# Two transformer blocks on eight cores: row 0's chain placed first ahead of the attention loop, and a rearranged tail

## The chip, the cores and the metric

The kernel runs on the 8 cores of one Trainium2 chip. Each core takes 2 of the 16 batch rows and works alone. The metric is the device time of the slowest core in microseconds, as the median of several executions.

## The reference, cut to what matters

x is (16, 256, 128). Two blocks follow each other, each with two sublayers, every one of which has the form

```
h = layernorm(x) * (1 + scale) + shift
x = x + gate * sublayer(h)
```

with scale, shift and gate from `silu(c) @ wmod`, where a gate is kept at least 0.25 away from zero.

```
SCAN    g = sigmoid(h @ Wg + bg);  s = (1-g)*s + g*h over the 256 positions;  y = s @ Wout.T + bout
CHOOSE  logits = (h @ m1) @ m2 + mb, 8 groups of 64; in each group the first largest is picked
        y = (relu(h @ w1) at the 8 picked units) @ w2 + b2
ATTEND  16 heads of 64, rotary positions, causal softmax, y = heads @ wo.T
GELU    y = gelu((h @ U1) @ V1 + b1) @ U2 @ V2 + b2
```

## The kernel before, in words

Each core has row 0 and row 1, two tiles of 128 positions each (`ROWS = 2`, `NT = 2`). Every engine has its own list of instructions, written out by hand, and runs it in that order; semaphores tie the lists together. A step may therefore be delayed by what it needs or by what stands ahead of it on its own engine.

The sublayers SCAN and CHOOSE are run for both rows interleaved. CHOOSE is, for a row r: `to_d_major` (transposes of the normalised x), modulation to `hT`, logits (row 1 in two steps, `reduce_h`, a copy `hm` by ScalarE, `find_logits_1`), `find_top` and `find_hits` on VectorE, `turn_hits` (transposes on TensorE), `hits_out` (copy by ScalarE), `find_first` on TensorE, `first_out` (ScalarE, gives `picked`), `find_hidden` (products with w1), `pick_hidden` (VectorE, gives `hid`), `feed_out` (product with w2), then `apply_gate`, `add_step` and `next_stats` on VectorE and a root on GpSimd. `low_rank` multiplies U1 by V1 and U2 by V2; ScalarE copies the results to `uv1` and `uv2`. `gate_products` give the gates of later sublayers.

ATTEND runs over 16 units of two heads each (`UNITS = 16`, 8 of row 0, then 8 of row 1). For a unit u: `project(u)` (queries and keys), `rotate_swap` and `rotate_cos` (VectorE), `times_sine` and `add_turned` (GpSimd; unit 0 VectorE), `scores(u)`, `row_max` per head (VectorE), `exps` per head (ScalarE, gives `probs` and the sums), `invert(u)` (VectorE, widened inverse sums in `inv_wide`), `turn(u)` (6 transposes of probs and 2 of `inv_wide`), `turned_to_sbuf` per head (ScalarE copies a 128x512 bank), `weigh(u)` (product with the values), `scale_heads(u)` (VectorE), `project_out(u)` (added up in bank 7). The first values of row 0 are made by `first_v(0)` and `first_v(1)` and copied by `first_v_out` ahead of the loop, the others in slots of the loop. Units 0 and 1 are projected and scored ahead of the loop; in the loop TensorE's order for unit u is

```python
turn(u)
project(u + AHEAD)
scores(u + 2)
weigh(u)
fill_slot(u)
project_out(u - 1)
```

GELU for row 0 is started in the last units. Behind the loop come `turn` and `weigh` of the last two units, `project_out`, `up(0)` (products with uv1), `gelus` on ScalarE, `down(0)` (products with the gated uv2), and the same for row 1, whose x is complete only when the last unit is: add, statistics, root on GpSimd, normalise, `to_d_major(GELU, 1)`, modulate, `up(1)`, gelus, `down(1)`, add, store. In `down` the products of chunk c = 0 to 3 and tile j are added up in a bank (`DOWN_Y`).

Of the kernel before, what the change touches and what calls it, by code (L numbers as in the profile page):

```python
# [15 lines left out]
P = 128  # L16
# [15 lines left out]
FIRST_V_BANKS = (6, 3)  # L32
# [10 lines left out]
DOWN_Y = (6, 5)  # L43
# [12 lines left out]
def program(nc, a, out):  # L56
    ctx = ExitStack()
    with ctx:
# [3 lines left out]
        def sem(name):  # L62
            return ctx.enter_context(nc.semaphore(name))
# [142 lines left out]
        def nth(name, sublayer):  # L206
            return COUNTED[name].index(sublayer) + 1
# [9 lines left out]
            sem(f"attend_{n}") for n in ("qk_ps", "swapped", "turned_cos", "turned_sin", "added_by_dve", "added_by_pool"))  # L217
        oT_ps, oT_out, y_add = (sem(f"attend_{n}") for n in ("oT_ps", "oT", "y_add"))
# [49 lines left out]
        def _(sp):  # L268
# [23 lines left out]
            for r in range(ROWS):  # L292
                sp.wait_ge(each["x"][r], nth("x", GELU))
                sp.dma_start(out[:, r * NT:(r + 1) * NT, :], row_tiles(r)).then_inc(s_out, 16)
            sp.wait_ge(s_out, 16 * ROWS)
# [9 lines left out]
        def _(dve):  # L305
# [206 lines left out]
            dve.wait_ge(s_attn_c, 32)  # L512
            rotate_swap(0)
            find_hits(1, 1)
# [21 lines left out]
            for u in range(UNITS - 1):  # L536
# [22 lines left out]
                if u == UNITS - 3:  # L559
                    modulate(GELU, 0, bank[0][:, 0:T])  # L560
            scale_heads(UNITS - 2)
# [16 lines left out]
            for r in range(ROWS):  # L578
                add_gated(GELU, r, bank[DOWN_Y[r]][:, 0:T])

# [117 lines left out]
        def _(act):  # L698
# [106 lines left out]
            first_v_out(0)  # L805
            for h in range(2):
                exps(h)
            first_v_out(1)
            for u in range(UNITS):
# [14 lines left out]
                turned_to_sbuf(u, 1)  # L824
# [10 lines left out]
            for r in range(ROWS):  # L835
                gelus(r)

        @block.tensor
        def _(pe):
# [147 lines left out]
            pe.wait_ge(narrow, 1)  # L987
            pe.wait_ge(s_choose_w, 48)
            pe.wait_ge(mod_done, 6)
            find_hidden(0, 0)  # L990
            turn_hits(0, 0, 0)
            pe.wait_ge(gate_copied, 4)
            find_hidden(0, 1)
            turn_hits(0, 1, 5)
            gate_products(ATTEND, 4, 0)
            gate_products(GELU, 4, T)
            pe.wait_ge(narrow, 2)
            find_first(0, (1, 2))
            pe.wait_ge(s_rank_w, 80)
            low_rank(5, 0)  # L1000
# [3 lines left out]
            feed_out(0, 1)  # L1004
            to_d_major(CHOOSE, 1, halves(bank[0]))
# [9 lines left out]
            find_hidden(1, 0)  # L1015
# [8 lines left out]
            def down(r, chunks=range(FC)):  # L1024
                pe.wait_ge(uv2_gate_in, r + 1)
                for c in chunks:
                    pe.wait_ge(L[GELU]["act"][r], c + 1)
                    for j in range(NT):
                        last = pe.matmul(bank[DOWN_Y[r]][:, j * P:(j + 1) * P], hid[:, r, c, j * P:(j + 1) * P],  # L1029
                                         uv2_gated[:, r, c, :], start=(c == 0 and j == 0), stop=(c == FC - 1),  # L1030
                                         skip_group_check=True)
                if c == FC - 1:
                    last.then_inc(each["y"][r], 1)
# [36 lines left out]
            def turn(u):  # L1070
# [9 lines left out]
                if u == UNITS - 1:  # L1080
                    project_out(u - 2)
# [5 lines left out]
            def weigh(u):  # L1087
# [7 lines left out]
                pe.wait_ge(turned_out, 2 * u + 2)  # L1095
# [38 lines left out]
            turn_hits(1, 0, 1)  # L1134
            find_hidden(1, 1)
# [11 lines left out]
            scores(0)  # L1147
            pe.wait_ge(L[CHOOSE]["picked"][1], 2)
            first_v(1)
            project(3)  # L1150
            pe.wait_ge(L[ATTEND]["v"][0], 2)
            scores(1)
            pe.wait_ge(L[CHOOSE]["hid"][1], 2)
            for half in range(2):
                feed_out(1, half)
            for u in range(UNITS - 2):
                turn(u)
                if u + AHEAD < UNITS:
                    project(u + AHEAD)
# [10 lines left out]
            turn(UNITS - 1)  # L1170
            weigh(UNITS - 2)
# [4 lines left out]
            down(0, range(0, 2))  # L1176
            to_d_major(GELU, 1, halves(bank[4]))
            down(0, range(2, FC))
# [69 lines left out]
```

## Time and profile before

| what | us |
|---|---|
| median of the runs | 125.79 (125.51 to 128.32) |
| the profiled execution's own time | 125.64 |
| its span, slowest core (core 4) | 123.8 |
| spans of the other cores | 121.7 to 123.6 |
| granted TensorE clock, all cores | 0.999 to 1.000 |
| TensorE busy in the span | 113.9 (92%) |
| VectorE, ScalarE, GpSimd busy | 86.9, 70.3, 63.8 |

The span runs from a core's first instruction to its last; the time of an execution is some 1.8 us more. All rows are of core 4 and their times are us from its span's start. Engines: PE is TensorE, PEld its weight loads, DVE VectorE, ACT ScalarE, POOL GpSimd, SP the queue that starts transfers. L12 is line 12 of the kernel. A row of instructions in order of time can merge several of a kind (x4): its start is that of the first. An fp32 matmul or transpose is two instructions in these counts. Matmuls overlap, so on TensorE the distance of two starts is what an item takes, not its duration.

### The profile page before, as it was taken

What the parts mean: (1) busy time and instruction counts of PE and PEld (TensorE: products, weight loads), DVE (VectorE), ACT (ScalarE), POOL (GpSimd) and SP (SyncE); (2) the same over time, 40 slices, a digit from 0 to 9 for tenths busy, and PEclk for the clock granted to TensorE, in tenths of its full rate; (3) what the DMA queues carried; (4) which work ended last, traced back from release to release, by engine and by line L of the source; (5) the groups of instructions that cost most, each with busy time, mean ns of one, the idle gap of its engine ahead of it and who ended that gap; (6) DMA issues with size and microseconds to landing.
All of it is one profiled execution on the core that took longest, in us unless ns stands there. A gap on an engine that the chain in (4) does not pass through costs nothing.

```text
span 123.8 us, 2508 instructions; the slowest of 8 cores (121.7 to 123.8 us)
## 1 busy us (share of the span) xinstructions
PE 113.9 (92%) x761; PEld 83.6 (68%) x762; DVE 86.9 (70%) x348; ACT 70.3 (57%) x219; POOL 63.8 (52%) x68
## 2 busy tenths in 40 slices
PE   5998989998999699899999999999999998989891
PEld 1454666764685396676786787687678666678890
DVE  6544878656699969896778669869768796744411
ACT  3224180564135726956955865775695594995350
POOL 4234170352446983788497866498489572000400
DMA  3598999200000000000000000000000000000011
GB/s 77 95 236 151 279 351 330 105 5 0 0 0 0 3 0 5 0 0 5 0 0 5 0 0 0 5 0 3 3 0 0 5 0 0 0 0 8 0 42 42
DMA packets 3741, 5.44 MB, mean 44 GB/s; under 512 B 1134, under 2 KB 2671, under 8 KB 3728
## 3 DMA queue, kind: packets, MB, share of 16 engines
q1 hardware_dynamic: 3086, 5.02, 13.0%
q10 hardware_dynamic: 578, 0.13, 1.7%
q0 software_dynamic: 64, 0.13, 0.5%
q8 instruction: 6, 0.10, 0.3%
q14 instruction: 7, 0.06, 0.1%
HBM read 5.02 MB, written 0.26 MB: 43 GB/s over the span
## 4 chain that ended last, share of the span: by engine, by line
PE 73%; DVE 10%; ACT 5%; DMA 5%; issue 3%; SPq 1%; POOL 1%; DVEq 0%; ACTq 0%
PE bank L1051 10%; PE bank L1099 9%; PE bank L1067 9%; PE bank L1079 7%; PE bank L1037 6%; PE bank L1125 6%; DMA x<-in_x_dram 5%; PE bank L946 3%; PE bank L922 3%; PE bank L1084 3%; PE bank L1029 2%; PE bank L869 2%; PE bank L907 2%; PE bank L917 2%; ACT turned L776 1%
## 5 line engine op out<-in xcount | busy, mean ns | idle before, releaser
L641 POOL TENSOR_TENSOR rope_b<-rope_s,rope_tab 128x512 f32<-128x512 f32 x16 | 20.4, 1273 | 16.5 <-DVE rope_s L460 14.4
L650 POOL TENSOR_TENSOR qk<-rope_a,rope_b 128x512 f32<-128x512 f32 x15 | 19.1, 1276 | 1.2
L588 POOL TENSOR_TENSOR rstd<-var_eps,minus_half 128x2 f32<-128x2 f32 x8 | 5.9, 742 | 25.6 <-DVE var_eps L320 25.5
L776 ACT ACTIVATE turned<-bank 128x512 f32<-128x512 f32 x32 | 17.4, 595 | 2.2 <-PE bank L1084 2.0
L1051 PE MATMUL bank<-hT,w_attn 128*128 128x256 f32 x64 | 16.5, 381 | 0.0
L1067 PE MATMUL bank<-qk 64*128 64x128 f32 (+1 forms) x128 | 14.8, 350 | 1.2 <-ACT val L802 1.2
L785 ACT ACTIVATE probs<-bank,nmax 128x256 f32<-128x256 f32 x32 | 15.4, 481 | 0.0
L481 DVE CUSTOM_DVE_ANT_0 bank<-bank,causal 128x256 f32<-128x256 f32 x32 | 14.9, 466 | 0.0
L1099 PE MATMUL bank<-turned,val 128*64 128x256 f32 (+1 forms) x128 | 13.9, 338 | 0.8 <-ACT turned L776 0.8
L783 ACT ACTIVATE probs<-bank,nmax 128x128 f32<-128x128 f32 x32 | 11.8, 368 | 3.1 <-DVE nmax L481 3.1
L1099 PEld LDWEIGHTS bank<-turned,val 128*64 128x64 f32 x128 | 8.0, 136 | 8.1 <-issue 5.9
L1079 PE MATMUL bank<-ident,probs 128*128 128x128 f32 x96 | 13.1, 273 | 0.0
L1067 PEld LDWEIGHTS bank<-qk 64*128 64x128 f32 x128 | 8.4, 186 | 6.7 <-issue 3.8
L797 ACT ACTIVATE val<-bank 128x256 f32<-128x256 f32 x12 | 4.6, 382 | 14.5 <-PE bank L1037 14.5
L1051 PEld LDWEIGHTS bank<-hT,w_attn 128*128 128x128 f32 x64 | 11.1, 190 | 1.5 <-issue 0.5
L460 DVE STREAM_SHUFFLE rope_s<-bank 128x512 f32<-128x512 f32 x16 | 11.7, 729 | 0.0
L1079 PEld LDWEIGHTS bank<-ident,probs 128*128 128x128 f32 x96 | 11.0, 141 | 0.1
L479 DVE CUSTOM_DVE_ANT_0 bank<-bank,causal 128x128 f32<-128x128 f32 x32 | 9.5, 297 | 2.1 <-PE bank L1067 1.9
L463 DVE TENSOR_TENSOR rope_a<-bank,rope_tab 128x512 f32<-128x512 f32 x16 | 10.8, 674 | 0.0
L1037 PE MATMUL bank<-w_attn,hT 128*128 128x256 f32 (+1 forms) x28 | 10.5, 458 | 0.0
L508 DVE TENSOR_TENSOR oT<-bank,turned 128x256 f32<-128x256 f32 x16 | 6.7, 420 | 2.4 <-PE bank L1099 2.4
L460 DVE LOAD_MASK_SELECT rope_s<-bank x16 | 0.2, 14 | 11.4 <-PE bank L1051 11.2
(119 smaller groups left out, 223.5 us busy)
## 6 DMA issues: line engine op xcount, KB each, us to landing
w_attn<-in_w_attn_dram SPq DMA_DIRECT2D x3, 512.0 KB, 6.8
wmod<-in_wmod_dram SPq DMA_DIRECT2D x4, 192.0 KB, 7.1
w<-in_w_dram SPq DMA_DIRECT2D x2, 256.0 KB, 7.7
rope_tab<-in_rope_dram SPq DMA_DIRECT2D x1, 512.0 KB, 8.0
woT<-in_woT_dram SPq DMA_DIRECT2D x1, 512.0 KB, 9.2
x<-in_x_dram SPq DMA_DIRECT2D x2, 128.0 KB, 4.3
out_dram<-x SPq DMA_DIRECT2D x2, 128.0 KB, 1.7
m_bias<-in_m_bias_dram SPq DMA_DIRECT2D x1, 130.0 KB
```

What stands on the lines that cost most here:

```text
L460: dve.stream_shuffle(rope_s[:, u % 2, :], project_bank(u)[:, :], SWAP).then_inc(swapped, 1)
L481: dve.tensor_tensor_reduce(s[:, P:3 * P], s[:, P:3 * P], causal[:, :], -1.0, FAR, ALU.add, ALU.min, nmax[:, h % 4, 1:2]).then_inc(nmax_don ...
L641: pool.tensor_tensor(rope_b[:, u % 2, :], rope_s[:, u % 2, :], rope_tab[:, 2:4, :].rearrange("p a t -> p (a t)"), ALU.mult)\
L650: pool.tensor_tensor(qk[:, u % QK_DEPTH, :], rope_a[:, u % 2, :], rope_b[:, u % 2, :], ALU.add)\
L776: act.activation(turned[:, h % 4, :], turn_bank(u, side)[:, :], ACT.Copy).then_inc(turned_out, 1)
L783: act.activation(probs[:, h % 4, 0:P], s[:, 0:P], ACT.Exp, bias=nmax[:, h % 4, 0:1], scale=-1.0, accum_out=rsum[:, h % 4, 0:1])
L785: act.activation(probs[:, h % 4, P:3 * P], s[:, P:3 * P], ACT.Exp, bias=nmax[:, h % 4, 1:2], scale=-1.0, accum_out=rsum[:, h % 4, 1:2]).th ...
L1037: return pe.matmul(psum, hT[:, r, tok], w_attn[:, 2, cols], start=True, stop=True)
L1051: last = pe.matmul(project_bank(u)[:, i * T:(i + 1) * T], w_attn[:, i, cols], hT[:, r, :], start=True, stop=True)
L1067: last = pe.matmul(score_bank(h)[:, at], pair[:, queries], pair[:, keys], start=True, stop=True)
L1079: pe.transpose(turn_bank(u, side)[:, cols], probs[:, h % 4, cols], ident[:, :])
L1099: last = pe.matmul(weigh_bank(u)[side, kt * P:T], val[:, t, kt, head * DH:(head + 1) * DH], turned[:, h % 4, 2 * kt * P:(2 + kt) * P], sta ...
```

## The change

It has two parts.

Ahead of the loop:

- TensorE: `turn_hits(0, 0)` goes ahead of `find_hidden(0, 0)`, `turn_hits(0, 1)` ahead of `find_hidden(0, 1)`, `find_first(0)` ahead of the gate products, and `low_rank(5, 0)` behind both halves of `feed_out(0)`. `find_hidden(1, 0)` moves behind `project(0)` and `turn_hits(1, 0)`. `first_v(1)` goes ahead of `scores(0)` and writes bank 4, not 3; the wait for its copy moves behind `scores(1)`. `feed_out(1)` moves from ahead of `turn(0)` to behind it.
- VectorE: `find_hits(1, 1)` ahead of `rotate_swap(0)`.
- ScalarE: `first_v_out(1)` ahead of the first two `exps`.

Behind the loop:

- TensorE: `project_out(13)` moves from the middle of `turn(15)` to behind it, so that the inverse transposes come first; `down(0)` is no longer cut in two by `to_d_major(GELU, 1)` but stands whole ahead of it; `down(1)` adds up its two tiles in two banks and reports each tile by itself.
- VectorE copies the bank of the last head (31), which ScalarE did; the last add of row 1 is made tile by tile.
- Row 1's two tiles are stored by two transfers of 64 KB, the first started by the SP queue, the second by ScalarE's.

```diff
-FIRST_V_BANKS = (6, 3)
+FIRST_V_BANKS = (6, 4)
-DOWN_Y = (6, 5)
+DOWN_Y = ((6, 6), (5, 7))
@@ SP
-            for r in range(ROWS):
-                sp.wait_ge(each["x"][r], nth("x", GELU))
-                sp.dma_start(out[:, r * NT:(r + 1) * NT, :], row_tiles(r)).then_inc(s_out, 16)
-            sp.wait_ge(s_out, 16 * ROWS)
+            sp.wait_ge(each["x"][0], nth("x", GELU))
+            sp.dma_start(out[:, 0:NT, :], row_tiles(0)).then_inc(s_out, 16)
+            sp.wait_ge(each["x"][last_row], nth("x", GELU))
+            sp.dma_start(out[:, TILES - NT:TILES - 1, :], x[:, TILES - NT:TILES - 1, :]).then_inc(s_out, 16)
+            sp.wait_ge(s_out, 16 * (ROWS + 1))
@@ VectorE
+            find_hits(1, 1)
             rotate_swap(0)
-            find_hits(1, 1)
...
+            dve.wait_ge(turned_ps, 2 * UNITS)
+            dve.tensor_copy(turned[:, (2 * UNITS - 1) % 4, :], turn_bank(UNITS - 1, 1)[:, :]).then_inc(last_turned, 1)
             scale_heads(UNITS - 2)
             scale_heads(UNITS - 1)
...
-            for r in range(ROWS):
-                add_gated(GELU, r, bank[DOWN_Y[r]][:, 0:T])
+            add_gated(GELU, 0, bank[DOWN_Y[0][0]][:, 0:T])
+            dve.wait_ge(each["biased"][last_row], nth("biased", GELU))
+            for j in range(NT):
+                i = last_row * NT + j
+                dve.wait_ge(each["y"][last_row], nth("y", GELU) + j)
+                dve.tensor_tensor(x[:, i, :], x[:, i, :], bank[DOWN_Y[last_row][j]][:, j * P:(j + 1) * P], ALU.add)\
+                   .then_inc(each["x"][last_row], 1)
@@ ScalarE
             first_v_out(0)
+            first_v_out(1)
             for h in range(2):
                 exps(h)
-            first_v_out(1)
...
-                turned_to_sbuf(u, 1)
+                if u < UNITS - 1:
+                    turned_to_sbuf(u, 1)
...
+            act.wait_ge(each["x"][last_row], nth("x", GELU) + 1)
+            act.dma_start(out[:, TILES - 1, :], x[:, TILES - 1, :]).then_inc(s_out, 16)
@@ TensorE
+            turn_hits(0, 0, 0)
             pe.wait_ge(s_choose_w, 48)
             pe.wait_ge(mod_done, 6)
             find_hidden(0, 0)
-            turn_hits(0, 0, 0)
+            turn_hits(0, 1, 5)
             pe.wait_ge(gate_copied, 4)
             find_hidden(0, 1)
-            turn_hits(0, 1, 5)
+            pe.wait_ge(narrow, 2)
+            find_first(0, (1, 2))
             gate_products(ATTEND, 4, 0)
             gate_products(GELU, 4, T)
-            pe.wait_ge(narrow, 2)
-            find_first(0, (1, 2))
-            pe.wait_ge(s_rank_w, 80)
-            low_rank(5, 0)
             pe.wait_ge(L[CHOOSE]["picked"][0], 1)
             pe.wait_ge(s_w2, 16)
             feed_out(0, 0)
             feed_out(0, 1)
+            pe.wait_ge(s_rank_w, 80)
+            low_rank(5, 0)
...
             find_logits_1(1)
-            find_hidden(1, 0)
...
                     for j in range(NT):
-                        last = pe.matmul(bank[DOWN_Y[r]][:, j * P:(j + 1) * P], hid[:, r, c, j * P:(j + 1) * P],
-                                         uv2_gated[:, r, c, :], start=(c == 0 and j == 0), stop=(c == FC - 1),
-                                         skip_group_check=True)
-                if c == FC - 1:
-                    last.then_inc(each["y"][r], 1)
+                        last = pe.matmul(bank[DOWN_Y[r][j]][:, j * P:(j + 1) * P], hid[:, r, c, j * P:(j + 1) * P],
+                                         uv2_gated[:, r, c, :], start=(c == 0 and (j == 0 or r == last_row)),
+                                         stop=(c == FC - 1), skip_group_check=True)
+                        if c == FC - 1 and (j == NT - 1 or r == last_row):
+                            last.then_inc(each["y"][r], 1)
...
-                if u == UNITS - 1:
-                    project_out(u - 2)
                 pe.wait_ge(inv_done, u + 1)
...
-                pe.wait_ge(turned_out, 2 * u + 2)
+                pe.wait_ge(turned_out, 2 * u + (1 if u == UNITS - 1 else 2))
+                if u == UNITS - 1:
+                    pe.wait_ge(last_turned, 1)
...
             project(0)
             turn_hits(1, 0, 1)
+            find_hidden(1, 0)
             find_hidden(1, 1)
...
             first_v(0)
-            scores(0)
             pe.wait_ge(L[CHOOSE]["picked"][1], 2)
             first_v(1)
+            scores(0)
             project(3)
+            scores(1)
             pe.wait_ge(L[ATTEND]["v"][0], 2)
-            scores(1)
-            pe.wait_ge(L[CHOOSE]["hid"][1], 2)
-            for half in range(2):
-                feed_out(1, half)
+            pe.wait_ge(L[CHOOSE]["hid"][1], 1)
             for u in range(UNITS - 2):
                 turn(u)
+                if u == 0:
+                    pe.wait_ge(L[CHOOSE]["hid"][1], 2)
+                    for half in range(2):
+                        feed_out(1, half)
...
             turn(UNITS - 1)
+            project_out(UNITS - 3)
             weigh(UNITS - 2)
...
             up(0)
-            down(0, range(0, 2))
+            down(0)
             to_d_major(GELU, 1, halves(bank[4]))
-            down(0, range(2, FC))
             up(1)
             down(1)
```

## Rows read from the trace of the kernel before

**Rows 1.** Two stages: busy us (instructions) per engine, granted clock, DMA.

```profile
core 4: us, PE busy (x) PEld busy (x) DVE busy (x) ACT busy (x) POOL busy (x), PEclk, DMA share, GB/s
38.00:52.00 14.00, 12.22 (x82) 8.32 (x80) 12.36 (x52) 8.93 (x31) 11.17 (x10) 1.00 0.01 2
52.00:100.00 48.00, 48.00 (x371) 36.38 (x370) 37.53 (x168) 33.06 (x120) 34.92 (x29) 1.00 0.01 2
```

**Rows 2.** TensorE's instructions in order: start, us, line, [idle before <- waited for].

```profile
23.73 0.60 PE L937 MATMUL bank<-hitsT,first_bf 128*128 128x256 bf16 x4
...
25.69 2.02 PE L946 MATMUL bank<-w,hid 128*128 128x128 f32 x16 [0.30 <-DVE hid L388]
...
30.14 1.10 PE L917 MATMUL bank<-m_bias,hm 128*128 128x512 f32 x2 [0.56 <-ACT hm L760]
31.18 0.44 PE L869 MATMUL bank<-ident,xn 128*128 128x128 f32 x2
...
38.72 0.93 PE L1067 MATMUL bank<-qk 64*128 64x128 f32 x8
...
42.73 0.93 PE L1067 MATMUL bank<-qk 64*128 64x128 f32 x8 [1.16 <-ACT val L802]
43.58 2.05 PE L946 MATMUL bank<-w,hid 128*128 128x128 f32 x16
45.47 0.82 PE L1079 MATMUL bank<-ident,probs 128*128 128x128 f32 x6
...
46.35 1.03 PE L1051 MATMUL bank<-hT,w_attn 128*128 128x256 f32 x4
...
50.93 0.44 PE L1084 MATMUL bank<-ident,inv_wide 128*128 128x128 f32 x2 [0.62 <-DVE inv_wide L492]
```

**Rows 3.** ScalarE's instructions ahead of the loop, in order of time.

```profile
26.17 0.66 ACT L756 ACTIVATE uv<-bank 128x512 f32<-128x512 f32 x1
27.96 0.56 ACT L737 ACTIVATE hT<-bank,modT 128x256 f32<-128x256 f32 x1 [1.13 <-PE bank L869]
...
37.75 1.09 ACT L733 ACTIVATE picked<-bank 128x512 bf16<-128x512 f32 x2 [0.69 <-PE bank L937]
...
41.19 0.20 ACT L785 ACTIVATION_READ_ACCUMULATOR probs<-bank,nmax 128x1 f32 x1
```

**Rows 4.** VectorE's instructions ahead of the loop, in order of time.

```profile
21.07 0.69 DVE L380 TENSOR_TENSOR hits<-bank,top 128x512 bf16<-128x512 f32 x1
...
39.70 0.30 DVE L479 CUSTOM_DVE_ANT_0 bank<-bank,causal 128x128 f32<-128x128 f32 x1
...
40.92 1.29 DVE L388 SCALAR_TENSOR_TENSOR hid<-bank,picked 128x512 f32<-128x512 f32 x2
...
45.74 0.42 DVE L344 TENSOR_TENSOR step<-bank,gate 128x256 f32<-128x256 f32 x1 [1.01 <-PE bank L946]
...
50.44 0.43 DVE L492 STREAM_SHUFFLE inv_wide<-inv 128x256 f32<-128x256 f32 x1
```

**Rows 5.** The chain that ended last, behind the loop: start, us, what.

```profile
110.52 0.60 ACT turned L776
...
116.29 0.44 PE bank L869 x2
...
119.43 1.80 PE bank L1029 x16
```

**Rows 6.** Instructions behind the loop, TensorE and VectorE, each in order of time.

```profile
111.25 0.87 PE L1099 MATMUL bank<-turned,val 128*64 128x256 f32 x8 [0.36 <-ACT turned L776]
...
114.92 1.05 PE L1029 MATMUL bank<-uv_gated,hid 128*128 128x128 f32 x8
...
117.46 1.97 PE L1021 MATMUL bank<-hT,uv 128*128 128x256 f32 x8
...
108.91 0.44 DVE L492 STREAM_SHUFFLE inv_wide<-inv 128x256 f32<-128x256 f32 x1
...
116.84 0.54 DVE L335 TENSOR_SCALAR hT<-bank,modT 128x256 f32<-128x256 f32 x1 [0.60 <-PE bank L869]
...
121.25 0.42 DVE L571 TENSOR_TENSOR x<-x,bank 128x256 f32<-128x256 f32 x1 [3.17 <-PE bank L1029]
```

**Rows 7.** The SP queue's stores of x (two, 128 KB each).

```profile
out_dram<-x SPq DMA_DIRECT2D x2, 128.0 KB, 1.7
```

More of the change, by code:

```diff
@@ L217, in program @@
             sem(f"attend_{n}") for n in ("qk_ps", "swapped", "turned_cos", "turned_sin", "added_by_dve", "added_by_pool"))
+        last_turned = sem("attend_last_head_turned")
         oT_ps, oT_out, y_add = (sem(f"attend_{n}") for n in ("oT_ps", "oT", "y_add"))
```

## The prediction

> **What bounds the kernel now.** I read the stage table first. TensorE is busy for all of 52 to 100 us, and for 12.22 of the 14 us ahead of it [rows 1]: the attention loop runs at TensorE's own pace, so it hands on whatever delay it is entered with, and the work in it is not changed in amount. The whole change can therefore be priced at two places: by how much the first iterations of the loop are entered later or sooner, and what happens after the last one. Next I followed TensorE's own instructions up to the loop [rows 2], looking only at the idle time in brackets: 0.30 us ahead of feed_out(0), 0.56 ahead of find_logits_1(0), 1.16 ahead of scores(1), 0.62 ahead of the inverse transposes of turn(1). For each of these I took the row of the engine that is waited for [rows 3, 4]. Last I read the chain behind the loop and the rows beside it [rows 5, 6].
>
> **Row 0's part, 20 to 31 us: 0.7 us sooner, and nothing for it.** turn_hits(0, 1) stood behind both halves of find_hidden(0), and find_first(0) followed 1.17 us behind its start, at 23.73 [rows 2]. Its hits are done at 21.07 + 0.69 = 21.76 [rows 4], so in the new order it goes at about 21.83 and find_first(0) at 23.00, 0.73 sooner, and so does feed_out(0): 24.96 for 25.69 [rows 2]. Row 0's x, its statistics and xn for the attention come 0.73 sooner by the same chain, all on VectorE and GpSimd. Who needs them? to_d_major(ATTEND, 0), which stands behind find_logits_1(0) on TensorE, and that waits for hm of row 1, not for anything of row 0. Before, the transpose waited a little for xn: it went at 31.18, while the matmul ahead of it (0.86 us of issue, as its twin has a little later in the chain) had gone by 30.14 + 0.86 = 31.00 [rows 2]. So 0.18 us is all that the sooner xn could give here.
>
> It is lost to the move of low_rank(5, 0). That product stood in a gap (0.30 us of idle still left ahead of feed_out(0)) and its copy by ScalarE, uv1, ran at 26.17, ahead of the modulation at 27.96 [rows 3]. Now it is issued behind feed_out(0), at 26.82 to 27.72; the copy (0.6 us) starts at about 27.93, and the modulation of row 1, for which hm waits, can start only at 28.55, not 27.96. It ends at 28.55 + 0.56 = 29.1; reduce_h, which had stood free at 28.94 behind low_rank(4, 1), goes at 29.2, and find_logits_1(0) at 30.42 for 30.14 [rows 2]. Then the transpose at 31.28 and the second logits at about 31.55 for 31.45. Sum of this part: **+0.10 us**. Bounds: -0.18 (the copy gets in ahead of nothing) to +0.3 (nothing of the shift is absorbed).
>
> **The order from 32.3 to 38 us: nothing.** find_hidden(1, 0) moves behind project(0) and turn_hits(1, 0), and find_hits(1, 1) ahead of rotate_swap(0). TensorE issues the same matmuls without a gap from 31.45 to 38.7 either way, so project(1), turn_hits(1, 1), project(2) and find_first(1) keep their times, and picked(1) is done at 37.75 + 1.09 = 38.84 [rows 3], plus the 0.10. The rotations are hidden: rotate_cos(2) ended ahead of row_max(0) at 39.70 [rows 4], and the hits of row 1, 0.8 us sooner, are not waited for.
>
> **Row 1's values, scores and feed, 38.7 to 47 us: this is where it is decided.** scores(0) went at 38.72 [rows 2]. In the new order the wait for both halves of picked(1) and then first_v(1) stand ahead of it: the wait ends at about 38.94 + 0.1 = 39.07 and first_v(1) issues for 0.86, so scores(0) goes at 39.95, **1.2 us later**. Everything that hangs on it, row_max(0) at 39.70, pick_hidden(1) at 40.92 [rows 4] and exps(0), goes 1.2 us later as well. In return scores(1) is freed of a wait: it stood behind the second copy of the values, which ScalarE made behind both exps and which gave the idle 1.16 [rows 2]. Now it needs the exps of head 0 alone. Those were done with their sum's readout at 41.19 + 0.20 = 41.39 [rows 3], so 1.24 us later at 42.63, and scores(1) goes at about 42.75 for 42.73. Two changes of 1.2 us cancel: **0**.
>
> Then turn(0) comes ahead of feed_out(1). turn(0) is 6 and 2 transposes and took from 45.47 to 46.35, 0.88 us [rows 2]; feed_out(1) goes at 43.6 + 0.88 = 44.5 for 43.58, **0.9 us later**. The reason to look at it is its reader. VectorE stood idle for 1.01 us until feed_out(1) ended and then worked without a gap from 45.74 (apply_gate) over the add, row_max(3), statistics, the gate, rotate(4) and row_max(4) to the inverse of unit 1 at 50.44, and TensorE waited 0.62 us for that at 50.93 [rows 2, 4]. That chain is 45.74 to 50.93 = 5.2 us, all of it queued behind apply_gate(CHOOSE, 1) on one engine, and no instruction of it is moved ahead by the change. It now starts at 45.74 + 0.92 = 46.66. What could be late in its place is earlier: row_max(2), 1.24 later, ends at 45.9. So turn(1)'s inverse transposes go at 50.93 + 0.92 = 51.85, TensorE waits about 1.6 us where it waited 0.62, and the loop starts **+0.9 us** late with nothing behind to absorb it. Bounds: +0.65 (the wait for picked(1), 0.1 to 0.3 us, isn't there) and +1.2 (feed_out(1) is held to the whole delay of scores(0)).
>
> **The tail.** The inverse transposes of the last unit stood behind project_out(13) and issued at 109.71 (by the timeline); their operand is done at 108.91 + 0.44 = 109.35 [rows 6], so now they go at 109.41. VectorE's copy of head 31 (128x512, PSUM to SBUF) isn't in the trace: nearest rows are ScalarE's copy of such a tile, 0.60 [rows 5], and VectorE's 128x512 pick with a PSUM operand, 1.29 for two [rows 4]; I take 0.65. It runs beside ScalarE's copy of head 30, from 109.8 to 110.45, while VectorE had been idle until 110.94, when weigh(14) was done, so it delays nothing. weigh(15) waited 0.36 us for ScalarE [rows 6]; now it follows weigh(14) directly, at 110.87 for 111.25: -0.38 us. The last heads, project_out(15) and row 1's add (113.39) follow: 113.01.
>
> That 0.38 is then lost. Before, down(0) was cut in two: 8 matmuls, 0.89 us, ahead of to_d_major(GELU, 1) and 8 behind it, under VectorE's modulation. Now all 16 (1.80 us, as down(1) has) stand ahead of it: 114.92 - 0.38 + 1.80 = 116.34, where the transpose went at 116.29 [rows 5, 6]. xn, which was ready 0.04 ahead of that, is ready at 116.25 - 0.38 = 115.87, so it is TensorE's own queue that now comes last, and up(1) waits for the modulated h: 116.34 + 0.55 (transposes and wait) + 0.54 (the modulation) = 117.43 for 117.46 [rows 6]. Tail up to up(1): **0** (bounds -0.38, had the cut been left, and +0.1). The last add by tiles: the first tile's matmuls end 0.22 us sooner, its add runs beside the second's matmuls, and the second add is half as long as the 0.42 [rows 6] with a fixed part, about 0.3: **-0.1 us**. The store of 128 KB lands 1.7 us after its issue [rows 7]; two of 64 KB on two queues: between -0.3 and +0.2, I take 0, as both stores of the trace have the same size and nothing parts a fixed delay from the bytes.
> On the split store a page bears too. The Trainium skill (DMA: Bandwidth & Descriptors, Issuing engines are not separate DMA queues) says that transfers started by different engines share the same DMA engines and that a second issuer saves only issue time; no row here shows two stores at once. By that rule the sum stays as it is.
>
> **Sum.** +0.10 + 0 + 0.9 + 0 - 0.1 = +0.9 us on the profiled execution's 125.64 us (its span 123.8 and 1.8 around it) gives 126.5. That execution lies 0.15 under the median of the runs shown, 125.79, whose lowest is 125.51; I keep 126.5.
>
> **Rivals.** (A) The head costs nothing and the tail gives its gain. For it: turn(0) ahead of feed_out(1) fills TensorE while VectorE picks the hidden units, and exps(1) and the rest could run up to 0.25 us better than I have it; the 0.38 of the tail would show if xn, not TensorE, came last. Against it: the 1.01 us of idle on VectorE names feed_out(1) as what is waited for. Time: 125.64 - 0.4 = 125.2 to 125.9. Chance 0.18. (B) Faster by over 2%: 2.5 us would need every wait in rows 2, 0.30 + 0.56 + 1.16 + 0.62 = 2.64, to go, which happens only if the later inverse of unit 1 were off the path: 123.0. Chance 0.02. (C) Slower by over 2%, one mechanism: the wait ahead of turn(1), grown from 0.62 to 1.6 us and preceded by one of about 1 us, lets TensorE's clock fall to 1.2 GHz at the start of the loop. The loop is all TensorE, so each us at the lower level gives back half a us of work: above 1.6 us lost on top of my 0.9 the sum passes 2%, that is from 3.2 us at half rate; with 5 us it is 129.0. Against it: the granted clock is 1.00 in 38 to 52, where waits of 1.16 and 0.62 lie, and in every other stage up to the end [rows 1]. Chance 0.05.
> On that clock, the Trainium skill (TensorE: Matmul & The Clock Gate, Why this matters for your kernels) advises against idle gaps between bursts, since a throttled clock follows them; the trace has gaps of this kind and no fall. By the page's rule the change is in danger only if its gaps join up.
> (D) The row 0 part works as its name says, and the gain reaches the loop: it would be 0.73 less, 125.8, but needs the xn of row 0 to be waited for, and only 0.18 of that is there. It is inside the range of A; chance 0.05. The forecast itself has 0.70.
>
> **How the numbers follow.** Forecast: the two ends of the head (-0.18 + 0.65 and +0.3 + 1.2) with the tail (-0.4 to +0.2) give 125.7 to 127.3. The range reaches on to A and D: 125.2 to 127.3. What is left out is B, C and the edges, under 2 in 10. A change under 2% (2.5 us) is about what a measurement of this kernel can tell from no change: forecast, A and D all lie within it, 0.93; faster 0.02, slower 0.05.
>
> **What would show it.** Right: in the changed kernel find_first(0) some 0.7 us sooner but the logits of row 1 no sooner; scores(0) about 1.2 us later, with a short wait for ScalarE's picked at first_v(1); scores(1) within 0.2 of its old time; VectorE's wait for feed_out(1) ending near 46.7; TensorE waiting some 1.6 us for inv_wide in turn(1), then nothing until the last units; no wait for ScalarE at weigh(15); row 1's last transposes with no idle ahead of them, and up(1) waiting for VectorE. (Times of the slowest core, less its own shift at the start.) Wrong: if VectorE reaches the inverse of unit 1 without having waited for feed_out(1), if the loop has idle time on TensorE beyond its first iteration, or if the granted clock is under 1.0 there.

## The result, and the profile after

The changed kernel takes 127.95 us (median, 126.97 to 128.38), the kernel before 125.65 in the same set of runs: ratio 1.0186, 95% interval 1.0102 to 1.027. The forecast was 126.5 with a range of 125.2 to 127.3, so the sign was right, and the loss of 2.3 us is two and a half times the 0.9 us forecast and outside the range. The kernel is slower; whether by more than 2% the interval leaves open. Medians are of all executions, while ratios and their intervals leave out those far above the fastest of their kernel.

First the page and the list of cores. PEclk is the granted TensorE clock in 40 slices of the span, in tenths (9 is 90% or more).

```profile
span 125.8 us, 2510 instructions; the slowest of 8 cores (122.8 to 125.8 us)
...
PEclk9999999997799999999999999999999999999999
```

```profile
core 0: 124.4 us, clock 1.000
...
core 4: 125.8 us, clock 0.986
core 5: 125.5 us, clock 0.986
core 6: 124.8 us, clock 0.984
```

The page of the kernel before has no PEclk line, as no change of the clock was recorded on its slowest core. Here the clock falls on three cores of eight, in the tenth and eleventh slices on the slowest one. The stages of cores 4, 5 and 0 (the columns of [rows 1]) show how deep and where:

```profile
28.00:34.00 6.00, 5.44 (x18) 2.94 (x17) 2.48 (x6) 1.76 (x4) 2.18 (x3) 0.72 0.00 0
```

```profile
50.00:52.50 2.50, 1.44 (x8) 1.05 (x10) 1.96 (x14) 2.50 (x10) 2.05 (x2) 1.00 0.00 0
52.50:56.00 3.50, 3.50 (x18) 2.05 (x17) 3.05 (x13) 0.88 (x5) 2.71 (x3) 0.51 0.01 2
```

```profile
28.00:34.00 6.00, 5.44 (x28) 3.47 (x28) 3.66 (x11) 2.55 (x6) 2.19 (x3) 1.00 0.00 0
...
52.00:56.00 4.00, 4.00 (x33) 2.92 (x32) 3.46 (x18) 2.67 (x12) 2.82 (x3) 1.00 0.00 0
```

On core 4 (first fence) 28 to 34 us is granted 0.72 and TensorE issues 18 items where core 0 (third) issues 28 in the same busy time. On core 5 the loop runs at half rate, 1.2 GHz, for the 3.4 us from 52.5 on, right behind the wait in turn(1).

**Two losses are therefore mixed in one number**, and they must be parted. The cores also reach find_logits(0) about 2 us apart (at 15.68 us on core 1 of the kernel before, at 17.86 on core 4), so I take each core's time from its own find_logits(0) to the end of its last add: 103.82 to 103.84 on every core of the kernel before. After the change it is

| cores | from find_logits(0) to the last add | fall |
|---|---|---|
| 0, 1, 2, 3, 7 | 105.02 to 105.08 | none |
| 4, 6 | 106.61, 106.65 | from find_logits_1(0) on |
| 5 | 106.64 | from turn(1) on |

So **every core loses 1.22 us, and a fall costs 1.57 us more** where it happens. In each of the four timed executions of the changed kernel the slowest core is one with a fall. All further times are given from find_logits(0), 17.86 on core 4 before and 17.27 on core 0 after, unless they are rows. These are the rows of core 0, TensorE, which answer to [rows 2]. (In such rows an fp32 matmul counts as two instructions, but a transpose as one: the 6 and 2 transposes of a turn are x6 and x2.)

```profile
17.27 1.98 PE L919 MATMUL bank<-m,hT 128*128 128x512 f32 x4 [0.53 <-DVE hT L337]
...
22.41 0.60 PE L949 MATMUL bank<-hitsT,first_bf 128*128 128x256 bf16 x4
...
24.36 2.02 PE L958 MATMUL bank<-w,hid 128*128 128x128 f32 x16 [0.46 <-DVE hid L390]
26.31 1.12 PE L965 MATMUL bank<-v,u1T 32*128 32x512 f32 x2
27.37 0.44 PE L881 MATMUL bank<-ident,xn 128*128 128x128 f32 x2
27.73 1.15 PE L968 MATMUL bank<-v,u2T 32*128 32x128 f32 x8
28.82 0.65 PE L924 MATMUL bank<-hT,m 128*64 128x256 f32 x2
30.02 1.10 PE L929 MATMUL bank<-m_bias,hm 128*128 128x512 f32 x2 [0.56 <-ACT hm L769]
...
39.58 0.93 PE L1078 MATMUL bank<-qk 64*128 64x128 f32 x8
...
42.39 0.93 PE L1078 MATMUL bank<-qk 64*128 64x128 f32 x8 [0.82 <-ACT probs L794]
43.25 0.87 PE L1090 MATMUL bank<-ident,probs 128*128 128x128 f32 x6
...
44.18 1.95 PE L958 MATMUL bank<-w,hid 128*128 128x128 f32 x16
...
51.68 0.44 PE L1093 MATMUL bank<-ident,inv_wide 128*128 128x128 f32 x2 [1.74 <-DVE inv_wide L494]
```

| step | before | after | moved by |
|---|---|---|---|
| find_first(0) | 5.87 | 5.14 | -0.73 |
| find_logits_1(0) | 12.28 | 12.75 | +0.47 |
| scores(0) | 20.86 | 22.31 | +1.45 |
| scores(1) | 24.87 | 25.12 | +0.25 |
| feed_out(1) | 25.72 | 26.91 | +1.19 |
| inverse transposes of turn(1) | 33.07 | 34.41 | +1.34 |

The loop then has no wait, as before, and hands on the 1.34. VectorE on core 0, to be held against [rows 4], and GpSimd beside it:

```profile
46.23 0.42 DVE L346 TENSOR_TENSOR step<-bank,gate 128x256 f32<-128x256 f32 x1 [0.64 <-PE bank L958]
46.69 0.67 DVE L304 TENSOR_TENSOR x<-x,step 128x256 f32<-128x256 f32 x1
47.29 0.29 DVE L481 CUSTOM_DVE_ANT_0 bank<-bank,causal 128x128 f32<-128x128 f32 x1
...
51.18 0.44 DVE L494 STREAM_SHUFFLE inv_wide<-inv 128x256 f32<-128x256 f32 x1
```

```profile
45.81 1.27 POOL L659 TENSOR_TENSOR qk<-rope_a,rope_b 128x512 f32<-128x512 f32 x1
```

The add of x and step takes 0.67 us, where it took 0.42 before. It ends 0.28 us behind GpSimd's add_turned(3). Before, on core 4, GpSimd's add had run from 44.94 for 1.27 us, to 46.21, and VectorE's started at 46.20:

```profile
44.94 1.27 POOL L650 TENSOR_TENSOR qk<-rope_a,rope_b 128x512 f32<-128x512 f32 x1
...
46.20 0.42 DVE L302 TENSOR_TENSOR x<-x,step 128x256 f32<-128x256 f32 x1
```

That is the thread that the experiments pull on. One row speaks already on what kind of instruction is held: apply_gate, the multiplication at 46.23 with one operand in PSUM, lies wholly inside GpSimd's 45.81 to 47.08 and keeps its 0.42 us.

The tail of core 0, TensorE, VectorE and the stores:

```profile
110.16 0.44 PE L1093 MATMUL bank<-ident,inv_wide 128*128 128x128 f32 x2
...
110.98 1.52 PE L1110 MATMUL bank<-turned,val 128*64 128x256 f32 x16
...
117.09 0.38 PE L881 MATMUL bank<-ident,xn 128*128 128x128 f32 x2
118.18 1.99 PE L1032 MATMUL bank<-hT,uv 128*128 128x256 f32 x8 [0.71 <-DVE hT L337]
```

```profile
110.64 0.69 DVE L564 COPY turned<-bank 128x512 f32<-128x512 f32 x1 [0.53 <-PE bank L1093]
...
121.84 0.48 DVE L587 TENSOR_TENSOR x<-x,bank 128x128 f32<-128x128 f32 x2 [3.39 <-PE bank L1040]
```

```profile
out_dram<-x SPq DMA_DIRECT2D x1, 128.0 KB, 1.7
out_dram<-x SPq DMA_DIRECT2D x1, 64.0 KB, 1.7
out_dram<-x ACTq DMA_DIRECT2D x1, 64.0 KB, 1.7
```

### The profile page after: what moved, and what is told of

Same layout as the page of the kernel before. It is cut to its first block, busy times and chain, and to the rows that moved or that the text cites. A ratio compares the mean times of both kernels' runs of the same rounds, so it can differ in the third digit from the quotient of the medians.

```text
span 125.8 us, 2510 instructions; the slowest of 8 cores (122.8 to 125.8 us)
## 1 busy us (share of the span) xinstructions
PE 115.1 (91%) x761; PEld 84.0 (67%) x762; DVE 88.4 (70%) x350; ACT 70.1 (56%) x218; POOL 63.9 (51%) x68
## 4 chain that ended last, share of the span: by engine, by line
PE 82%; DVE 8%; ACT 5%; issue 3%; DVEq 0%; ACTq 0%
PE bank L1062 10%; PE bank L1110 10%; PE bank L1078 9%; PE bank L1090 8%; PE bank L1048 6%; PE bank L1136 6%; PE bank L876 4%; PE bank L1093 3%; PE bank L958 3%; PE bank L1032 3%; PE bank L934 3%; PE bank L929 3%; PE bank L1040 3%; PE bank L881 2%; PE bank L919 2%
## 5 line engine op out<-in xcount | busy, mean ns | idle before, releaser
L785 ACT ACTIVATE turned<-bank 128x512 f32<-128x512 f32 x31 | 16.9, 596 | 1.3 <-PE bank L1093 1.0
L1093 PE MATMUL bank<-ident,inv_wide 128*128 128x128 f32 x32 | 6.2, 276 | 1.7 <-DVE inv_wide L494 1.7
```

The costliest lines, as they stand in the source:

```text
L785: act.activation(turned[:, h % 4, :], turn_bank(u, side)[:, :], ACT.Copy).then_inc(turned_out, 1)
```

## The experiments

The counts of falls are of cores with a granted clock under 0.99, over all executions of a kernel. In the kernel before they are 10 of 480 (60 executions), in the changed one 17 of 32. The other times given are of the one execution of each kernel whose trace was kept.

**1. The tail alone.** The kernel before with all edits of the change behind the loop.

> The kernel before with the change's tail alone. Theory (the whole loss is ahead of the loop: a later start of the loop by 1.33 us on every core, and on some cores a fall of TensorE's clock that costs 1.56 us more; the tail is right as forecast): on each core the time from find_logits(0) to the last add is 103.82 - 0.10 = 103.7 us, no fall of the clock on any core, so 0.1 us under the kernel before, 125.5. Rival (the tail's new copies and stores cost part of the 2.3 us, or the clock falls because of the tail): 0.5 us or more over the kernel before.

125.12 us, ratio 0.9965 (0.9947 to 0.9982); 103.70 to 103.75 on every core; no fall in 96. As the theory has it, the tail gives 0.1 us up to the last add. Behind it the stores give about 0.1 more: a core ends 2.02 to 2.10 us after its last add, where it was 2.16 to 2.23. The timed runs show 0.44 us (0.23 to 0.66 by the interval); what makes the rest stays open.

**2. The head alone.** The kernel before with all edits ahead of the loop.

> The kernel before with the change ahead of the loop alone. Theory: 103.82 + 1.33 = 105.15 us on a core whose clock stays, and some of the eight cores with a fall (106.7), so 2.3 to 2.5 us over the kernel before, as much as the whole change. Rival (the tail has a share): at least 0.5 us less than the whole change.

127.99 us, ratio 1.0187 (1.015 to 1.0223); 105.13 to 105.16 on cores without a fall, 106.60 to 106.73 with one; 23 falls of 48. The whole loss is ahead of the loop.

**3. low_rank(5, 0) back in its place** in the changed kernel.

```diff
+            pe.wait_ge(s_rank_w, 80)
+            low_rank(5, 0)
             pe.wait_ge(L[CHOOSE]["picked"][0], 1)
             pe.wait_ge(s_w2, 16)
             feed_out(0, 0)
             feed_out(0, 1)
-            pe.wait_ge(s_rank_w, 80)
-            low_rank(5, 0)
```

> The whole change, but low_rank(5, 0) issued ahead of feed_out(0) again. Theory (low_rank(5, 0) takes 1.06 us of TensorE's time in the way of row 1, and it leaves TensorE with little but short and narrow work and two waits until find_logits_1(0), where two of the three cores that lost their clock lost it): find_logits_1(0) goes at about 12.05 us after find_logits(0) for 12.75, feed_out(0) at 7.6 for 7.09, the loop starts about 0.6 sooner than in the whole change, an undisturbed core takes 104.4 to 104.5, and no clock falls ahead of find_logits_1(0); a fall behind the wait in turn(1) remains possible, so 125.9 to 127.8. Rival (the fall has nothing to do with that stretch and comes from the later wait alone): cores still lose their clock near find_logits_1(0).

127.29 us, ratio 1.0132 (1.0078 to 1.0186). find_logits_1(0) at 12.10, cores without a fall 104.53 to 104.56: 0.5 us back. In the profiled execution no fall near find_logits_1(0) and one behind turn(1); 10 falls of 48, which is under half the rate of the changed kernel.

**4. feed_out(1) back in front of turn(0)** in the changed kernel.

```diff
-            pe.wait_ge(L[CHOOSE]["hid"][1], 1)
+            pe.wait_ge(L[CHOOSE]["hid"][1], 2)
+            for half in range(2):
+                feed_out(1, half)
             for u in range(UNITS - 2):
                 turn(u)
-                if u == 0:
-                    pe.wait_ge(L[CHOOSE]["hid"][1], 2)
-                    for half in range(2):
-                        feed_out(1, half)
```

> The whole change, but feed_out(1) issued ahead of turn(0) again. Theory (VectorE's chain from feed_out(1) to the inverse of unit 1 sets the start of the loop): apply_gate(CHOOSE, 1) goes at 28.1 us after find_logits(0) for 28.96, the wait for inv_wide in turn(1) is 0.9 us where it was 1.74, an undisturbed core takes 104.2 for 105.05, and the clock can fall near find_logits_1(0) only. Time 125.9 to 127.8. Rival (something else in the chain, such as the scores, is late as well): the loop starts less than 0.4 us sooner.

128.2 us, ratio 1.02 (1.0163 to 1.0236), cores without a fall 105.04 to 105.05, 23 falls of 48: **nothing back, the theory fell.** apply_gate goes at 28.18, as expected, but the add behind it lasts 1.46 us for 0.42 and ends where it ended in the changed kernel, 0.28 us behind GpSimd's add_turned(3). On core 3, which has no fall:

```profile
44.33 1.27 POOL L659 TENSOR_TENSOR qk<-rope_a,rope_b 128x512 f32<-128x512 f32 x1
...
44.42 1.46 DVE L304 TENSOR_TENSOR x<-x,step 128x256 f32<-128x256 f32 x1
```

A new theory: two chains meet at that add, one from feed_out(1), one from scores(0) over row_max(0), rotate_swap(3) and GpSimd, and VectorE's add of two SBUF tiles stands still while GpSimd works on SBUF tiles of its own.

**5. Only feed_out(1) behind turn(0)**, in the kernel before (the edit of experiment 4, turned round, waiting for both halves of hid).

> The kernel before with one edit: feed_out(1) behind turn(0). Theory (two chains meet at add_step(CHOOSE, 1): feed_out(1) over apply_gate, and rotate_swap(3) over GpSimd's add_turned(3), during which VectorE's add of two SBUF tiles stands still; whichever is later sets the start of the loop): here GpSimd's part is not later, so feed_out(1) alone sets it; apply_gate goes at 28.7 us after find_logits(0) for 27.89, the inverse of unit 1 goes on TensorE at 33.9 for 33.08, an undisturbed core takes 104.6 for 103.82. Rival (feed_out(1)'s place never mattered, as the fourth experiment alone would say): 103.8.

126.94 us, ratio 1.0124 (1.0009 to 1.0239); 104.64 to 104.68 on every core, the apply_gate at 28.71, one fall of 32. As expected: +0.83 us on each core. (The timed runs differ by more; experiment 6 shows why that can be.)

**6. Only the values ahead of the scores**, in the kernel before.

```diff
-FIRST_V_BANKS = (6, 3)
+FIRST_V_BANKS = (6, 4)
...
-            scores(0)
             pe.wait_ge(L[CHOOSE]["picked"][1], 2)
             first_v(1)
+            scores(0)
             project(3)
+            scores(1)
             pe.wait_ge(L[ATTEND]["v"][0], 2)
-            scores(1)
```

with `first_v_out(1)` ahead of the exps.

> The kernel before with one edit: first_v(1) and its copy ahead of scores(0) and the exps, in bank 4. feed_out(1) stays ahead of turn(0). Theory of the two chains: scores(0) goes 1.2 us later, and with it row_max(0), rotate_swap(3) and GpSimd's add_turned(3), which now ends at 29.6 for 28.35; VectorE's add_step starts at 28.4 and is held until then, about 1.4 us long for 0.43; the inverse of unit 1 goes at 34.2 for 33.08 and an undisturbed core takes 104.9. Rival (my forecast's chain from feed_out(1) alone): scores(1) and feed_out(1) keep their times, so 103.8 to 103.9.

127.59 us, ratio 1.0123 (1.0071 to 1.0176); 104.90 to 104.95 on every core. GpSimd and VectorE on core 1:

```profile
45.20 1.27 POOL L650 TENSOR_TENSOR qk<-rope_a,rope_b 128x512 f32<-128x512 f32 x1
...
45.30 1.45 DVE L302 TENSOR_TENSOR x<-x,step 128x256 f32<-128x256 f32 x1
```

feed_out(1) is where it was, and still every core loses 1.08 us: the add starts 0.10 behind GpSimd's and ends 0.28 behind its end. Each of experiments 5 and 6 costs about what the two cost together, since they are two chains to one point: 0.83 and 1.08 alone, 1.04 together. There are 8 falls of 80.

The timed runs of this experiment differ by more, about 1.5 us by the ratio. A third thing enters there: a core can come late to find_logits(0). In the profiled execution core 4 reaches it at 18.87 us, the others at 15.48 to 16.90, and from there on it loses no more than they do. At the start of core 4 the same TensorE items last nearly twice as long as on core 0, as at the lower level of the clock, though the profile gives a granted clock of 1.00 there. Core 4, then core 0:

```profile
7.59 1.06 PE L864 MATMUL bank<-filler 128*128 128x512 bf16 x2
...
11.18 1.91 PE L966 MATMUL bank<-m_bias,m1T 128*128 128x512 f32 x2
```

```profile
6.16 0.59 PE L864 MATMUL bank<-filler 128*128 128x512 bf16 x2
...
8.30 1.02 PE L966 MATMUL bank<-m_bias,m1T 128*128 128x512 f32 x2
```

The kernel before has the same on its core 4 (1.06 us for the first of these rows), so it is not the edit's doing. The times from find_logits(0) leave it out, and so do the counts of falls.

**7. Only row 0's order**, in the kernel before: the edits from `turn_hits(0, 0, 0)` to `low_rank(5, 0)`.

> The kernel before with one edit: the new order of row 0's hits, find_first(0), the gate products, feed_out(0) and low_rank(5, 0). Theory (part of the loss is a fall of TensorE's clock, and this order brings it on near find_logits_1(0)): feed_out(0) goes at 7.09 us after find_logits(0) for 7.83, but find_logits_1(0) at 12.75 for 12.29; an undisturbed core takes about 104.1, and some cores have a fall near find_logits_1(0) that costs 1.6 more, so the slowest core and the time are 1.2 to 1.9 us over the kernel before. Rival (the falls need the long wait in turn(1)): no core falls, 0.2 to 0.3 us over the kernel before.

127.19 us, ratio 1.0103 (1.0011 to 1.0195); cores without a fall 104.12 to 104.14; 14 falls of 32, with a fall 105.64 to 105.82. The edit is worth +0.30 us by its order, and alone it has nearly as many falls as the whole change, though the wait in turn(1) is the old one.

**8. Fillers in the waits** of the changed kernel, 11 products of constants that nobody reads.

```diff
+            keep_warm(5, 2)
             pe.wait_ge(L[CHOOSE]["picked"][0], 1)
...
+            keep_warm(3, 2)
             find_logits_1(0)
...
+            keep_warm(3, 3)
             scores(1)
...
+                if u == 1:
+                    pe.wait_ge(swapped, 5)
+                    pe.wait_ge(turned_cos, 5)
+                    keep_warm(0, 4)
                 pe.wait_ge(inv_done, u + 1)
```

> The whole change with eleven products of constants that nobody reads, put in TensorE's waits: 2 ahead of feed_out(0), 2 ahead of find_logits_1(0), 3 ahead of scores(1), 4 ahead of the inverse transposes of turn(1). Theory (the waits make the clock fall, and the fall costs 1.56 us on a core that has it): no core falls, each core takes 105.0 to 105.1 as the undisturbed ones of the whole change, and the time is 1.2 us over the kernel before, 1.1 us under the whole change. Rival (the falls come from elsewhere, as power or the neighbours' load): as many falls as in the whole change, 2.3 us over the kernel before.

126.9 us, ratio 1.0107 (1.0052 to 1.0162), 1.05 us under the changed kernel's median in its own runs; 104.96 to 105.02 on every core; 4 falls of 80 where there were 17 of 32. So filling the waits takes most of the falls away and costs nothing in order. That the idle time alone brings them on isn't shown, as the products also make the light work around the waits heavier.

**9. row_max(3) ahead of the add**, in the kernel of experiment 6.

```diff
-            add_step(dve, CHOOSE, 1)
             row_max(3)
+            add_step(dve, CHOOSE, 1)
```

> The sixth experiment (first_v(1) ahead of scores(0) in the kernel before) with row_max(3) ahead of add_step(CHOOSE, 1) on VectorE. Theory (VectorE's add of two SBUF tiles stands still while GpSimd's add_turned(3) runs, row_max with its PSUM tile does not): row_max(3) goes at 28.4 us after find_logits(0) and takes its 0.73, add_step starts at about 29.0, ends at 29.8, the inverse of unit 1 goes 0.45 sooner, and a core takes 104.45 for 104.90. Rival (the add waits for a semaphore or for something that row_max needs too): row_max(3) is held instead, and the core takes 104.9.

126.23 us, ratio 1.01 (1.0028 to 1.0173); 104.43 to 104.46 on every core, 0.47 us back, no fall in 32. Core 0:

```profile
45.62 0.29 DVE L479 CUSTOM_DVE_ANT_0 bank<-bank,causal 128x128 f32<-128x128 f32 x1
45.64 1.27 POOL L650 TENSOR_TENSOR qk<-rope_a,rope_b 128x512 f32<-128x512 f32 x1
...
46.20 0.99 DVE L302 TENSOR_TENSOR x<-x,step 128x256 f32<-128x256 f32 x1
```

row_max keeps its duration beside GpSimd (a PSUM tile in and out, one SBUF operand), the add does not. With apply_gate in the changed kernel, an instruction of the add's own kind and size that keeps its 0.42 us with an operand in PSUM, this points to where the operands lie and not to a missing semaphore or the type of instruction.

**10. The tail with down(0) cut again**, in the kernel of experiment 1.

```diff
-            down(0)
+            down(0, range(0, 2))
             to_d_major(GELU, 1, halves(bank[4]))
+            down(0, range(2, FC))
```

> The kernel before with the change's tail, but down(0) cut in two around to_d_major(GELU, 1) as before. Theory (0.38 us that the last inverse transposes gain is lost in the uncut down(0)): the transposes go 0.38 us sooner than in the kernel before, a core takes 103.82 - 0.38 - 0.10 = 103.35 us, the time is 0.45 to 0.5 under the kernel before. Rival (another wait, such as the gelus, takes it): 103.7 as with the change's tail.

103.35 to 103.37 on every core: 0.47 under the kernel before, 0.36 of it by the cut (103.36 for experiment 1's 103.72); one fall of 96. 124.97 us for 125.47, ratio 0.9992 (0.9958 to 1.0026): what all eight cores show is too small for the timed runs.

**11. invert(1) earlier**, on top of 10.

```diff
-            find_gate(ATTEND)
             for u in range(UNITS - 1):
...
+                if u == 0:
+                    invert(1)
                 if u + 2 < UNITS:
                     row_max(2 * u + 4)
                 if u == UNITS - 3:
                     row_max(2 * u + 5)
-                invert(u + 1)
+                if u > 0:
+                    invert(u + 1)
                 if u < UNITS - 3:
                     row_max(2 * u + 5)
+                if u == 0:
+                    find_gate(ATTEND)
```

> The kernel of the experiment before this one, with VectorE's invert(1) ahead of row_max(4) and find_gate(ATTEND) behind row_max(5). Theory (the inverse of unit 1 is what the start of the loop waits for, 0.62 us): that wait goes, up to 0.46 us of it kept, as ScalarE's copy for weigh(1) comes last next; a core takes 102.9 us, the time is 0.9 under the kernel before. Rival (row_max(4), pushed back, delays the exps and takes it all back): 103.3.

102.98 to 103.01 on every core, 0.37 less, 3 falls of 96; 124.41 us, ratio 0.9943 (0.9902 to 0.9983).

**12. Row 0's order with low_rank(5, 0) ahead of feed_out(0)**, on top of 11.

> The same, with the change's order of row 0's hits and find_first(0), but low_rank(5, 0) ahead of feed_out(0). Theory: find_logits_1(0) goes at 12.10 us after find_logits(0) for 12.29, as in the third experiment, and the loop starts 0.1 to 0.2 sooner; a core takes 102.75 us and no clock falls. Rival (scores(0) and what hangs on it come last, and they don't move by it; or shorter work ahead of the wait brings on falls of the clock): 102.9 or more.

102.78 to 102.80 on every core, 124.28 us, **ratio 0.9923 (0.9893 to 0.9952)**, no fall in 56: this version beats both kernels, the one before by 1.0 us on each core. Its order of row 0 is that of experiment 7, which had 14 falls of 32, but for the place of low_rank(5, 0). TensorE at the start of its loop, core 5:

```profile
42.43 0.93 PE L1083 MATMUL bank<-qk 64*128 64x128 f32 x8 [1.16 <-ACT val L815]
...
49.86 0.38 PE L1098 MATMUL bank<-ident,inv_wide 128*128 128x128 f32 x2
50.07 1.03 PE L1067 MATMUL bank<-hT,w_attn 128*128 128x256 f32 x4
51.38 0.93 PE L1083 MATMUL bank<-qk 64*128 64x128 f32 x8 [0.28 <-ACT probs L798]
```

The wait for inv_wide is gone; of its 0.62 us 0.28 came back at scores(3), which waits for the exps that the later row_max(4) puts off. I had expected the copy for weigh(1) to be what comes last next; that was wrong.

## Why the prediction was wrong

**The bound was right, and so was the tail up to its last add.** The loop hands on its start. On a core without a fall the transposes of to_d_major(GELU, 1) stand 0.04 us later relative to the loop, up(1) waits for VectorE alone, the last head's copy took 0.69 for the 0.65 taken, weigh(15) follows without a wait (x16 in one row), the whole is worth -0.11 for -0.1 (experiment 1). The split store, taken as 0, gave about 0.1 us more there: a store of 64 KB landed 1.6 us after its issue, one of 128 KB 1.7. By the rule of the Trainium skill (DMA: Bandwidth & Descriptors, Issuing engines are not separate DMA queues) the second queue would save issue time only; no run here has both stores on one queue, so none shows it.

**Row 0: the gain was lost, but not as put.** find_first(0) came 0.73 sooner as forecast, find_logits_1(0) 0.47 later for 0.28. I had let ScalarE's copy uv1 come last. By the rows it was TensorE itself: feed_out(0), low_rank(5, 0), the transposes, low_rank(4, 1) and reduce_h follow one another from 24.36 to 28.82 without a wait, and low_rank(5, 0) holds it 27.37 - 26.31 = 1.06 us, not the 0.90 taken. Term: +0.10 forecast, +0.30 measured (experiment 7).

**The step that failed in the sum** is "turn(0) comes ahead of feed_out(1)": that chain, 5.2 us from apply_gate to the inverse, was taken as the only one, and of the delay of scores(0) I wrote that two changes of 1.2 us cancel. They cancel for scores(1): it moved by 0.25, no more than the 0.30 that row 0's order alone gives it (experiment 7). They don't for what else hangs on scores(0): VectorE's order carries the 1.45 us over row_max(0), the hidden units and rotate_swap(3) to GpSimd's add_turned(3), and that holds VectorE's next add of two SBUF tiles. I checked row_max(2) as what could be late next, on VectorE alone; the thing that was late was on another engine and had no semaphore to VectorE at all, so no row of waits would name it. In the kernel before the two met within 0.01 us (46.21 and 46.20), which a reader of the timeline could have seen. Term: +0.9 forecast, +1.04 measured (1.34 - 0.30). That the size came out near is luck, as the mechanism was half of it: without the edit I blamed, nothing changes (experiment 4). With both terms the order costs 1.22 us, which the range would have held; what took the time out of it is the clock.

**The main miss is rival C**, the fall of TensorE's clock, given 0.05 and nothing in the sum. I argued it away by "the granted clock is 1.00 in 38 to 52, where waits of 1.16 and 0.62 lie". It was also put at one place only, the start of the loop. There it did happen, on core 5, and a granted clock under 1.0 in the loop was one of my signs of being wrong. But in the kept traces of the kernels with low_rank(5, 0) behind feed_out(0) (the changed one, experiments 2, 4 and 7) 12 of 16 falls begin 12.3 to 12.9 us after find_logits(0), around find_logits_1(0), and two at turn(1). The wait of 0.56 us ahead of find_logits_1(0) is unchanged. What is new is what stands ahead of it: behind feed_out(0) TensorE has, from 26.31 to 30.02 in the rows above, nothing but products with 32 rows of weights, transposes and reduce_h with its 64 columns, and then the wait, while before low_rank(5, 0) stood ahead of feed_out(0).

That place decides most of the falls. The four kernels with low_rank(5, 0) behind feed_out(0) and nothing in the waits have 77 of 160; with it ahead again there are 10 of 48 (experiment 3) and none of 56 (experiment 12); with the waits filled 4 of 80 (experiment 8). The price per us was right: 3.4 us at half rate cost 1.57 us. The metric is the slowest of eight cores, so one fallen core is enough: 1.22 us of order and some 1.1 us of falls make the 2.3.

The Trainium skill (TensorE: Matmul & The Clock Gate, Why this matters for your kernels) warns of long idle gaps between bursts. The gaps ahead of these falls are short, 0.46 and 0.56 us on core 0, and they didn't join up: TensorE works between them, from 24.36 on. The clock fell all the same, so on this point the runs decide, and not what I took from the page.

What stays open: which of the waits and light products bring on a fall, and whether idle time or light work counts, since each edit changed both. Experiment 3 has 10 falls of 48 with the stretch ahead of find_logits_1(0) mended, experiment 6 has 8 of 80 with the scores later and nothing else, experiment 8 has 4 of 80 with the waits filled, and the kernel before has 10 of 480. The share of each stretch wasn't tried.

## What to carry to other kernels

Where an engine's order is changed, follow every chain that leaves the delayed instruction to the end of the stretch, on all engines, and list beside each VectorE instruction with two SBUF operands what GpSimd does at that moment: a collision there shows as a longer instruction, not as a wait. Part a time over many cores into what each core loses and what a few lose, by a common starting point, before explaining it. A wait on TensorE that cost nothing in its old place cost the clock here once light work was gathered ahead of it; work that fills the waits ahead of a dense stretch can be worth more than the time it fills (1.05 us in experiment 8).

## What the runs showed of the hardware

- VectorE's fp32 add of two SBUF tiles of 128x256, 0.42 us alone, took 1.45 to 1.46 us when it started 0.09 to 0.10 us behind a GpSimd operation of 1.27 us on SBUF tiles, and ended 0.28 us behind that in every case (experiments 4 and 6). Started 0.88 us behind it took 0.67 (the changed kernel), 0.56 us behind it 0.99 (experiment 9), with the same end. Beside the same operation row_max (experiment 9) and a multiplication of the same size with one operand in PSUM (the changed kernel) kept their time. The Trainium skill (SBUF — State Buffer, SBUF: two separate sides) has it: a pair of ports that VectorE, with two SBUF inputs, and GpSimd lock for a whole instruction, so that the second stands still, if the GpSimd one reads SBUF; these rows agree.
- TensorE's clock fell from 2.4 to 1.2 GHz (granted 0.51 in the stretch from 52.5 us on core 5) on single cores, each by itself, and at different places in the same program; on a core of this kernel one fall cost 1.57 us of 105.
- A granted clock of 1.00 at the start of a profile doesn't prove the full rate: with 1.00 for 4.8 to 14 us on core 4 of experiment 6 the same two fp32 instructions took 1.91 us that took 1.02 on core 0.
- A store of 64 KB took nearly as long to land as one of 128 KB: 1.6 us in experiment 1 and 1.7 in the changed kernel, for 1.7.
